# The first unit's relative chunks made inside stage one's last batch, and one block for both stages

**Profile.** The page is one execution under the profiler, slowest core; times in us unless marked ns, Lnnn a source line. Parts: engine busy times, 40 slices in busy tenths (PEclk is TensorE's granted clock), DMA queues, the critical chain, the costliest instruction groups (busy, mean ns, idle before and its releaser), DMA issues. The chain is left out here.

```text
span 781.7 us, 19102 instructions
## 1 busy us (share of the span) xinstructions
PE 648.1 (83%) x8066; PEld 471.8 (60%) x8066; DVE 551.1 (70%) x928; ACT 557.1 (71%) x654; POOL 273.9 (35%) x185
## 2 busy tenths in 40 slices
PE   4527743499999999999999999997779899898993
PEld 2213313367667667676676766764568688687682
DVE  3829983277777778778787777876665757768546
ACT  1445542389798798988989889887657867778663
POOL 2213341806309045090450813601062181441801
PEclk9777875589999999999999999998989999999998
DMA  3471376122314214123142231404020000000001
GB/s 72 114 268 56 100 216 188 18 62 58 101 32 95 64 52 114 55 75 83 44 114 63 66 93 35 123 29 136 14 81 2 0 1 1 1 27 2 1 27 55
DMA packets 40143, 53.53 MB, mean 68 GB/s; under 512 B 5664, under 2 KB 30528, under 8 KB 37632
## 3 DMA queue, kind: packets, MB, share of 16 engines
q1 hardware_dynamic: 40056, 52.28, 24.6%
HBM read 39.59 MB, written 11.94 MB: 66 GB/s over the span
## 5 line engine op out<-in xcount | busy, mean ns | idle before, releaser
L961 PE MATMUL p_s<-q_sb,k_sb 96*128 96x128 bf16 (+1 forms) x1600 | 171.0, 249 | 18.3 <-DVE probs L1107 14.5
L1225 ACT ACTIVATE probs<-p_s 128x1024 f32<-128x1024 f32 x160 | 156.6, 1017 | 18.2 <-DVE p_s L1116 10.6
L1225 ACT ACTIVATE probs<-probs 128x1024 f32<-128x1024 f32 x128 | 133.5, 1055 | 46.4 <-DVE probs L1107 46.2
L1005 PE MATMUL p_o<-probs,v_sb 128*32 128x128 f32 (+1 forms) x3200 | 159.8, 331 | 7.5 <-ACT o_acc L1243 4.7
L961 PEld LDWEIGHTS p_s<-q_sb,k_sb 96*128 96x128 bf16 x1600 | 113.0, 100 | 77.6 <-issue 29.4
L917 POOL TENSOR_SCALAR_AFFINE_SELECT even_b<-even_b 128x2048 f32<-128x2048 f32 x32 | 75.4, 2357 | 220.2 <-ACT even_b L1236 220.2
L1107 DVE TENSOR_TENSOR probs<-p_s,even_b 128x1024 f32<-128x1024 f32 x96 | 115.0, 1220 | 27.5 <-PE p_s L961 15.4
L1005 PEld LDWEIGHTS p_o<-probs,v_sb 128*32 128x32 f32 x3200 | 84.6, 111 | 40.7 <-issue 13.5
L1654 PE MATMUL p_z<-hid_hi,h_hi 128*128 128x512 f32 x256 | 102.0, 398 | 1.7 <-POOL hid_lo L1575 1.7
L1657 PE MATMUL p_z<-hid_lo,h_hi 128*128 128x512 f32 x256 | 101.0, 395 | 0.0
L982 PE MATMUL p_s<-q_rows,rel_w 72*128 72x64 bf16 x2048 | 84.8, 197 | 18.2 <-DVE probs L1107 8.7
(11 more groups left out here) (177 smaller groups left out, 883.7 us busy)
## 6 DMA issues: line engine op xcount, KB each, us to landing
k_sb<-k_dram SPq DMA_DIRECT2D x48, 192.0 KB
q_sb<-q_dram SPq DMA_DIRECT2D x16, 576.0 KB
q_rows<-qr_dram SPq DMA_DIRECT2D x42, 192.0 KB
q_dram<-q_parts SPq DMA_DIRECT2D x12, 256.0 KB, 6.1
k_dram<-k_parts SPq DMA_DIRECT2D x12, 256.0 KB, 6.1
qr_dram<-q_turned SPq DMA_DIRECT2D x12, 256.0 KB, 6.1
x_all<-in_L_attn_x_dram SPq DMA_DIRECT2D x4, 512.0 KB, 4.7
every<-in_L_ffn_h_w_dram SPq DMA_DIRECT2D x2, 1024.0 KB, 8.2
```

The lines of the kernel that those rows point to most:

```text
L961: last = nc.tensor.matmul(slot[:, c:c + n * BLK], k_sb[hg][:, h * S + j * BLK:h * S + (j + 1) * BLK], ap(q_sb[hg], at, [[HG * S, KROWS], [ ...
L1005: last = nc.tensor.matmul(p_o[32 * h:32 * h + 32, at:at + blocks * BLK], v_sb[hg][:, j, h * 32:(h + 1) * 32], probs[n % PBUFS][:, h, col * ...
L1225: nc.scalar.activation(to, got, ACT.Exp, scale=SCALE).then_inc(t_exp, 1)
```

**Timings so far.**

| what | value |
|---|---|
| median of three runs | 781.52 us (781.38 to 782.22) |
| the profiled execution, its own time | 783.46 us |
| its span in the trace | 781.7 us |
| busy: PE, DVE, ACT, POOL | 648.1, 551.1, 557.1, 273.9 us |
| granted TensorE clock, 112 to 126 us / 130.5 to 153.2 us / 200 to 540 us | 0.74 / 0.50 / 0.98 of full |
| last flag (L565 on DVE), start | 125.91 us |
| first relative chunk in the second block (L982 on PE), start | 130.52 us |
| one copy of an even chunk on ACT (L1236) | 1.02 us |

**Computes.**

```python
def attn(x, Wq, bq, Wk, bk, Wv, bv, Wo, bo, rel_key):     # b=4, s=1024, e=128, h=16, hd=8, p=256
    q = split_heads(x @ Wq + bq); k = split_heads(x @ Wk + bk); v = split_heads(x @ Wv + bv)
    scores = einsum('bhid,bhjd->bhij', q, k)
    rel = einsum('bhid,pd->bhip', q, rel_key)
    rel_idx = clip(j - i + p - 1, 0, p - 1)
    bias = take_along_axis(rel, rel_idx, axis=3)
    logits = where(j <= i, (scores + bias) * hd ** -0.5, -inf)
    out = softmax(logits) @ v
    return merge_heads(out) @ Wo + bo
def ffn(x, ...):                                            # 128 -> 512 -> 512 -> 512 -> 128
    h = silu(lin(x, w1)) * lin(x, w2)
    h = gelu(lin(h, h1)); h = gelu(lin(h, h2))
    return lin(h, w3)
x = x + layernorm(attn(layernorm(x)))
x = x + layernorm(ffn(layernorm(x)))
```

**Modification.** Stage one, the exact-maxima branch and attention become functions of one block, called one after the other on each engine, with no barrier between. In the last batch, TensorE makes the first unit's even chunks 0 to 3 ahead of the bound's matmuls, 4 and 5 behind them, 6 and 7 behind the flags' matmuls, in two PSUM slots that held q and k; ScalarE copies all eight, GpSimd masks them and, earlier, widens v. The loads of the first unit (both halves) go out at the head of batch 2. The bound has two bf16 parts. The last batch's q is turned by VectorE at the end. Loops over the batches are unrolled. The buffers that attention shares with stage one's late tiles are guarded by `room_free`.

```diff
+MPARTS = 2
+FIRST_BEFORE = 4
...
         def batch(b, first, last):
-                if last:
-                    sp.wait_ge(s_qst, 16 * PARTS * b)
-                    sp.wait_ge(s_kst, 16 * PARTS * b)
-                    sp.wait_ge(s_mst, 16 * (b - 1))
-                    sp.wait_ge(s_rst, 16 * PARTS * b)
+            if b == 2:
+                sp.wait_ge(s_mst, 16)
                 sp.dma_start(q_rows[:, :], ap(qr_dram, 0, ...)).then_inc(t_qr[0], 16)
-                    load_k(0, 0)
-                    load_q(0, 0)
+                for hg in range(2):
+                    load_k(0, hg)
+                    load_q(0, hg)
             if not first:
                 shift(b - 1)
...
+    def gpsimd_one(pool):
...
+        for b in range(B - 1):
...
+            if b == 1:
+                pool.wait_ge(s_vst, 1)
+                for hg in range(2):
+                    widen(pool, 0, hg)
+        for m in range(MASKS):
+            masks(pool, 0, m)
+        pool.wait_ge(s_gap, B + 3)
...
             def shift_rest(b):
-                dve.wait_ge(s_mhi, b * 2 + 1)
-                nc.vector.tensor_tensor(m_rest[:, :], m_neg[:, :], m_parts[:, 0, :], ALU.subtract).then_inc(s_mr, 1)
+            dve.wait_ge(s_mneg, b * 2 + 2)
+            nc.vector.scalar_tensor_tensor(out=m_parts[:, 1, :], in0=p_tr[0:H, :], scalar=-1.0, in1=m_parts[:, 0, :],
+                                           op0=ALU.mult, op1=ALU.subtract).then_inc(s_mr, 1)
-            def shift_low(b):
...
+        shift_rest(B - 1)
+        low_q(B - 1)
             dve.wait_ge(s_gsum, 1)
             nc.vector.tensor_reduce(out=flags[:, :], ...).then_inc(s_gap, 1)
+        low_k(B - 1)
+        dve.wait_ge(s_rst, 16 * PARTS * (B - 1))
+        for part in range(PARTS):
+            if part == 2:
+                dve.wait_ge(s_low, B * 2 - 1)
+            nc.vector.tensor_copy(turned_view(q_turned, part), untouched_view(q_parts, part)).then_inc(s_turned, 1)
...
+    def scalar_one(act):
...
+            nc.scalar.activation(q_pos[:, :], qf[:, :], ACT.Relu).then_inc(s_pos, 1)
+            if last_batch:
+                for c in range(FIRST_BEFORE):
+                    copy_act(act, "even", c)
             if not first:
                 act.wait_ge(s_turned, b * PARTS)
                 act.wait_ge(s_qst, b * (16 * PARTS))
                 act.wait_ge(s_kst, b * (16 * PARTS))
             nc.scalar.activation(q_parts[:, 0, :], qf[:, :], ACT.Identity).then_inc(s_hi, 1)
...
+            if not first:
+                act.wait_ge(s_mst, b * 16)
             for j in range(2):
                 act.wait_ge(s_u, b * 2 + j + 1)
-                nc.scalar.activation(m_neg[:, j * 512:(j + 1) * 512], p_tr[0:H, j * 512:(j + 1) * 512],
+                nc.scalar.activation(m_parts[:, 0, j * 512:(j + 1) * 512], p_tr[0:H, j * 512:(j + 1) * 512],
                                      ACT.Identity, scale=-1.0).then_inc(s_mneg, 1)
...
+            if last_batch:
+                for c in range(FIRST_BEFORE, FILL):
+                    copy_act(act, "even", c)
...
         def batch(b, first, last_batch):                      # tensor_one
             if not last_batch:
                 transposes(b + 1, False)
                 project_qk(b + 1, False)
+            else:
+                pe.wait_ge(s_rw, 32)
+                pe.wait_ge(s_qf, B)
+                pe.wait_ge(s_kf, B)
+                for c in range(FIRST_BEFORE):
+                    relative(pe, "even", c)
             bound(b)
...
+        for c in range(FIRST_BEFORE, FIRST_BEFORE + 2):
+            relative(pe, "even", c)
             pe.wait_ge(s_mneg, B * 2)
+        pe.wait_ge(s_mr, B)
...
+        for c in range(FIRST_BEFORE + 2, FILL):
+            relative(pe, "even", c)
+        pe.wait_ge(s_gap, B + 3)
...
+    def room_free(eng, m):
+        if m >= 2:
+            eng.wait_ge(s_turned, PARTS * B)
+            eng.wait_ge(s_qst, 16 * PARTS * B)
+            eng.wait_ge(s_kst, 16 * PARTS * B)
+        if m == 3:
+            eng.wait_ge(s_mst, 16 * B)
...
+    with nc.Block() as block:
+        @block.sync
+        def _(sp):
+            sync_one(sp)
+            sync_far(sp)
+            sync_two(sp)
...
```

More of the change, by code:

```diff
@@ L290, in build, with batches @@
     KX = 4
[L292 to L297, removed]
+    def batches(body):
+        for b in range(B):
+            body(b, b == 0, b == B - 1)
     sp = nc.sync
@@ new lines, in gpsimd_one, with step @@
+    def gpsimd_one(pool):
+        def step(ins, n):
+            ins.then_inc(s_pool, 1)
+            pool.wait_ge(s_pool, n)
+        step(nc.gpsimd.memset(ident[:, :], 0.0), 1)
+        step(nc.gpsimd.affine_select(out=ident[:, :], in_=ident[:, :], compare_op=ALU.not_equal, fill=1.0,
+                                     base=0, pattern=[[-1, 128]], channel_multiplier=1), 2)
+        step(nc.gpsimd.memset(rel_w[64:KROWS, :], 0.0), 3)
+        step(nc.gpsimd.memset(hmask[:, :], 1.0), 4)
+        step(nc.gpsimd.affine_select(out=hmask[:, :], in_=hmask[:, :], compare_op=ALU.is_ge, fill=0.0,
+                                     base=0, pattern=[[0, 2], [-HD, GAP]], channel_multiplier=1), 5)
+        step(nc.gpsimd.affine_select(out=hmask[:, :], in_=hmask[:, :], compare_op=ALU.is_ge, fill=0.0,
+                                     base=HD - 1, pattern=[[0, 2], [HD, GAP]], channel_multiplier=-1), 6)
+        step(nc.gpsimd.memset(hneg[:, :], 0.0), 7)
+        step(nc.gpsimd.memset(gap_one[:, :], 0.0), 8)
+        nc.gpsimd.memset(pads[:, 0, :], 0.0)
+        step(nc.gpsimd.memset(pads[:, 1, :], 1.0), 9)
+        for p in range(2):
+            pad = v_sb[p][:, :, :].rearrange("p n (h d) -> p n h d", h=HG)
+            step(nc.gpsimd.memset(pad[:, :, :, HD:32], 0.0), 10 + 2 * p)
+            step(nc.gpsimd.memset(pad[:, :, :, HD:HD + 1], 1.0), 11 + 2 * p)
+        for b in range(B - 1):
+            for part, made in enumerate((s_hi, s_mid, s_low)):
+                pool.wait_ge(made, b * 2 + 1)
+                if b > 0 and part == 0:
+                    pool.wait_ge(s_rst, 16 * PARTS * b)
+                nc.gpsimd.tensor_copy(turned_view(q_turned, part), untouched_view(q_parts, part)).then_inc(s_turned, 1)
+            if b == 1:
[5 more added lines that the diff above has]
+        pool.wait_ge(s_gap, B + 3)
@@ new lines, in tensor_one, with transposes, project_qk, project_v @@
+    def tensor_one(pe):
+        pe.wait_ge(s_pool, 2)
+        def transposes(b, first):
+            pe.wait_ge(s_xh, b + 1)
+            if isinstance(b, int) and b == 1:
+                pe.wait_ge(s_xT, 2)
+            elif not first:
+                pe.wait_ge(s_mneg, b * 2 - 2)
+                pe.wait_ge(s_gap, b - 1)
+                pe.wait_ge(s_mr, b - 1)
+            for t in range(NB):
+                last = nc.tensor.transpose(p_tr[:, t * 128:(t + 1) * 128], xh[:, t, :], ident[:, :])
+                if t % 4 == 3:
+                    last.then_inc(s_tr, 1)
+        def project_qk(b, first):
+            pe.wait_ge(s_xT, b * 2 + 2)
+            for bank, w, done, left in ((p_q, wq_sb, s_q, s_qf), (p_k, wk_sb, s_k, s_kf)):
+                if not first:
+                    pe.wait_ge(left, b)
+                for j in range(2):
+                    last = nc.tensor.matmul(bank[:, j * 512:(j + 1) * 512], w[:, :], xT[:, j * 512:(j + 1) * 512],
+                                            start=True, stop=True)
+                last.then_inc(done, 1)
+        def project_v(b, first):
+            if not first:
+                pe.wait_ge(s_vst, b)
+            for t in range(NB):
+                last = nc.tensor.matmul(p_v[:, t * 128:(t + 1) * 128], xT[:, t * 128:(t + 1) * 128], wv_sb[:, :],
+                                        start=True, stop=True)
+            last.then_inc(s_v, 1)
+        def bound(b):
+            pe.wait_ge(s_sel, b + 1)
+            pe.wait_ge(s_pos, b + 1)
+            pe.wait_ge(s_own, b + 1)
+            for j in range(2):
+                c = slice(j * 512, (j + 1) * 512)
+                nc.tensor.matmul(p_tr[0:2 * GAP, c], k_sel[:, 0, :], q_pos[:, c], start=True, stop=False)
+                nc.tensor.matmul(p_tr[0:2 * GAP, c], k_sel[:, 1, :], qf[:, c], start=False, stop=False)
+                nc.tensor.matmul(p_tr[0:2 * GAP, c], hneg[:, :], own[:, c], start=False, stop=True).then_inc(s_u, 1)
+        def batch(b, first, last_batch):
+            if not last_batch:
+                transposes(b + 1, False)
+                project_qk(b + 1, False)
+            else:
+                pe.wait_ge(s_rw, 32)
[3 more added lines that the diff above has]
+                    relative(pe, "even", c)
+            bound(b)
+            if not last_batch:
+                project_v(b + 1, False)
+        pe.wait_ge(s_relt, 16)
+        for x in range(P // 128):
+            last = nc.tensor.transpose(p_v[0:HD, x * 128:(x + 1) * 128], rel_n[:, x, :], ident[:, :])
+        last.then_inc(s_gtr, 1)
+        transposes(0, True)
```

(242 more changed lines are left out.)

1330 lines of the change are left out of this document (551 added, 779 removed).

**Estimate beforehand.** The first biased add, waiting for GpSimd's masks, was taken to bound the kernel. First chunks at about 107.7, masks to about 129 and VectorE's turns to about 131 gave 153.2 - 131 = 22 us less: 759.5 us, range 751 to 768.

**After the run.** Change in run time: -2.4%.

| | before | changed |
|---|---|---|
| median (runs) | 781.45 us (4) | 760.82 us (4, 759.88 to 764.49) |
| ratio to before, 95% interval | | 0.9755 (0.9722 to 0.9788) |
| profiled execution, its own time / span | 783.46 / 781.7 us | 764.49 / 762.5 us |
| first mask starts | 133.58 us | 105.73 us |
| last flag starts | 125.91 us | 119.67 us |

The kernel is 20.6 us faster between the two medians; the ratio, 0.9755, makes it 19.1 us. In the profiled executions the first biased add comes 19.4 us earlier, and everything behind it takes as long as before (628.5 and 628.7 us): what the change wins, it wins ahead of that add. The profiled execution of the changed kernel is the longest of its four.

A forecast was written before the change was run, and what follows sets the result against it.

The forecast's parts named there:

- What bounds the kernel there: Ahead of attention's first biased add at 153.23: VectorE waited 11.96 us for GpSimd's masks; what that add gains the end gains.
- The early loads: Last batch: 3.5 MB from about 80.3 to 100 hold batch 1's bound store and ScalarE; q and k 5 us late.
- First two chunks copied: The copies of attention's first two chunks were to be done at about 107.7 us.
- Eight masks in 19.6 us: On GpSimd, four pairs of masks at 4.9 us a pair, ending at 127.3 at the soonest.
- its way to a slower kernel: Early loads hold stage one 7 us longer, VectorE slows masks to twice 19.6 us; add about 156, 784 us; slower: 0.04.
- The last two chunks and VectorE's three turns set the add at 131: Behind bound and flag matmuls the last two chunks make masks about 129; VectorE's three turns and the branch make about 131.

**Why the prediction came out as it did.**

The main cause of the measured 20.6 us is that attention's first biased score add starts 19.4 us earlier, at 133.84 us instead of 153.23, because the eight masks on GpSimd that it waits for start 27.85 us earlier, at 105.73 instead of 133.58, though they take 8.45 us longer. Five different edits, each of which moved that instant, moved the time with it, within 0.3%. The forecast of 759.5 us (751 to 768) met the measured 760.82, but several of its steps missed and offset each other in part, so that its closeness is in part luck.

- **What bounds the kernel there: right.** It said that the first add waits for GpSimd's masks and that all behind it follows. The add still waits 8.49 us for the last mask, and the rest takes 628.7 us against 628.5.
- **The early loads: right in kind, 2 us off.** It said that attention's first loads, 3.5 MB issued ahead from 80.3 us and done at about 100, hold batch 1's small bound store, and ScalarE behind it, so that the last batch's q comes out of PSUM at 102.5. ScalarE was held to 99.30 and q came out at 100.27. Two errors offset here. Batch 1 had ended 4.6 us earlier than before (last store at 75.05 against 79.69), which the forecast had left out of the start of the loads; and from their start at 75.62 the store's release took 23.7 us, where 20 were forecast for the loads. First two chunks copied: 107.7 forecast, 105.6 measured. With the loads put back to the head of the last batch the kernel was 4.6 us slower, so the stall costs less than late loads do.
- **Eight masks in 19.6 us: the step that failed.** The sum took the masks' length from the kernel before, where VectorE has only copies from PSUM to make beside the first of them and is then idle for 11.96 us, and so had them end at 127.3 at the soonest, 129 with the two chunks that are made last. They took 28.1 us and ended at 133.80. Of the 8.45 us more, 5.9 are the fifth mask, which lasted until 2.24 us after VectorE's last copy of the turned q; the rest is of the first three, which took 3.05 to 3.32 us instead of 2.36. With the copies of the turned q moved to ScalarE the fifth mask fell from 8.25 to 5.36 us. The forecast had this as its way to a slower kernel (masks twice as long) and gave it nothing in the likely case; it cost 8.45 of the 19.6 us that it could have.
- **The last two chunks and VectorE's three turns set the add at 131: failed.** It added about 1.7 us to the masks for the last two chunks, and 2 us behind them for VectorE's copies and a branch. The last two chunks were copied by 122.21, and no mask waited for them. The three copies took 2.95 us in all and ended at 124.09; after one more copy VectorE stood idle for 8.49 us. The add came at 133.84, 0.04 us behind the last mask: VectorE's own length was not what it waited for, but what VectorE had held up.

So the masks were 8.45 us too short in the sum, and the terms that were too long (the first chunks by 2.1 us, the last two by 1.7, VectorE's turns by 2) hid 5.8 of it. What is left is 2.8 us at the add (131 against 133.84), and 1.4 us in the time (22 us of gain against 20.6).

The trace shows the contention both ways: a mask by itself takes 2.36 us, and four times one ended 2.21 to 2.24 us after the VectorE instruction that it had met; VectorE's subtract of two SBUF tiles took 3.35 us instead of 1.21 beside a mask. The Trainium skill states this in "SBUF — State Buffer", section "SBUF: two separate sides": VectorE and GpSimd share one pair of ports as an exclusive lock, taken by whichever starts first for its whole instruction, and VectorE needs it in a 2-port mode or, against a GpSimd instruction that reads SBUF, with two SBUF inputs. The trace agrees for the first four masks: VectorE's instructions with one input in PSUM, such as the 1.21 us bound subtract at 117.40 beside the fourth mask, were not stretched, and that mask took its 2.36 us; the first three met subtracts and products of two SBUF tiles and were held. It does not bear out who comes first for the fifth mask: on record that mask starts at 118.08, 0.46 us ahead of VectorE's subtract at 118.54, and was held all the same.

What each part of the change brought, by taking it back alone: making the chunks only behind the flags cost 1.4% (the add at 142.62), the barrier between stage one and attention 0.8% (141.27), the loads at the last batch 0.6% (140.22). These do not add up to the gain of 2.45%; all three act on the same stretch ahead of the add. The bound in two parts was not tried alone; that batch 1 ended 4.6 us earlier is seen, how much of it is the bound's is open.

**What to carry to other kernels.**

Before you fill an idle engine's hole with another engine's work, look at what the two share: eight masks that ran in 2.36 us apiece while VectorE copied from PSUM or stood idle took 28.1 us instead of 19.6 when they were moved beside its splits and copies within SBUF. Find the one instant that all later work follows (here the first biased add) and read each edit by it; it told the time within 0.3% for six kernels. Removing a barrier pays when there is work that needs nothing of the slowest engine: here two score steps and two odd chunks that run while GpSimd still masks; with the barrier put back the kernel took 7.5 us more.

**What the runs showed of the hardware that was not expected.**

VectorE kept the fifth of the eight masks out over a run of six instructions, not over one. In the changed kernel these are a subtract, the flags' reduction, a second subtract and the three copies of the turned q, from 118.54 to 124.09 us. In other kernels the same mask got in behind the first subtract, and the two courses go with a gap of a few hundredths of a microsecond. In the changed kernel the reduction starts at 119.67, before the subtract ahead of it ends (118.54 + 1.20 = 119.74), and the fifth mask stays shut out until the last copy ends. With the turned q copied twice, the same reduction starts at 119.73, behind the subtract's end at 119.72 (118.52 + 1.20); there the fifth mask got in and ended at 121.94, and from then on mask and copy alternated, three copies in 9.34 us. The kernel with the barrier put back did the same (the reduction at 120.20, the subtract's end at 120.17; three copies 9.31 us), and so did the one with late loads (126.76 and 126.74; 9.35 us). With the turn on ScalarE the reduction started ahead of the subtract's end again (119.90 and 119.97), and the mask was shut out until VectorE's next subtract had ended.

That the gap is the cause is not shown, and a mask does not need one in general. In the changed kernel the second mask got in behind a subtract that ended at 110.05, though VectorE's next one had started at 109.97, and the third behind one that ended at 113.32, though the next instruction had started at 113.25. What decides it for the fifth mask stays open. Either course sums to nearly the same end: masks done at 133.80 in the changed kernel, masks and copies done at 131.84 and 132.69 in the one with the barrier.

Moving a copy costs what the new engine takes for it: the turn of one 128x1024 bf16 part took 0.98 us on VectorE undisturbed, 1.92 us on ScalarE and 1.95 to 3.00 us on GpSimd before the change.
